# A 16-phase attention and tree-FFN kernel: the max pass 28 slots ahead of the key pass in place of 24, and own slots for three late preparations

**Trace summary.** The page is one execution under the profiler, slowest core; times in us unless marked ns, Lnnn a source line. Parts: engine busy times, 40 slices in busy tenths (PEclk is TensorE's granted clock), DMA queues, the critical chain, the costliest instruction groups (busy, mean ns, idle before and its releaser), DMA issues.

```text
span 1294.5 us, 18868 instructions
## 1 busy us (share of the span) xinstructions
PE 1128.0 (87%) x6160; PEld 559.3 (43%) x6160; DVE 925.2 (71%) x2599; ACT 722.7 (56%) x1457; POOL 304.7 (24%) x324
## 2 busy tenths in 40 slices
PE   5599997898997989969898899979899798898986
PEld 3133443454443454434543444435444344444444
DVE  3568685876986778857788668767698578766744
ACT  3066763666564754747556564656656465464551
POOL 3011102303241131502223022320324115252210
PEclk9599998999998999989999899989999898998988
DMA  7250400405013040322204140050401303021000
GB/s 206 51 115 17 98 17 17 131 1 131 2 54 110 18 99 1 92 73 55 61 1 138 27 114 1 6 158 1 114 2 43 105 18 98 1 62 38 18 1 33
DMA packets 67121, 75.33 MB, mean 58 GB/s; under 512 B 12464, under 2 KB 52816, under 8 KB 67024
## 3 DMA queue, kind: packets, MB, share of 16 engines
q1 hardware_dynamic: 66960, 74.09, 21.5%
q0 software_dynamic: 64, 0.03, 0.0%
HBM read 12.45 MB, written 4.19 MB: 13 GB/s over the span
## 4 chain that ended last, share of the span: by engine, by line
PE 51%; DVE 17%; SPq 8%; DMA 8%; issue 7%; ACT 4%; POOL 2%; DVEq 0%; POOLq 0%; ACTq 0%
PE ps_work L1180 13%; PE ps_out L1097 11%; PE ps_key L1073 10%; PE ps_max L1051 9%; DVE neg_max L812 6%; PE ps_work L1205 5%; DMA q_stack<-shift_rows 5%; SPq L454 3%; SPq L478 3%; DMA x_kept<-x_moved 3%; ACT probs L720 2%; PE ps_work L1151 2%; SPq L480 2%; DVE scratch L995 1%; DVE scratch L965 1%
## 5 line engine op out<-in xcount | busy, mean ns | idle before, releaser
L720 ACT ACTIVATE probs<-ps_key 128x512 f32<-128x512 f32 (+3 forms) x1024 | 514.4, 518 | 487.9 <-PE ps_key L1073 483.7
L812 DVE TENSOR_REDUCE neg_max<-ps_max 128x1 bf16<-128x512 f32 x512 | 338.9, 685 | 155.6 <-PE ps_max L1051 155.1
L1073 PE MATMUL ps_key<-q_stack,k_stack 97*128 97x512 bf16 (+3 forms) x1024 | 362.7, 357 | 89.3 <-DMA q_stack<-shift_rows 78.0
L1051 PE MATMUL ps_max<-k_stack,q_stack 96*128 96x512 bf16 (+3 forms) x1024 | 364.5, 359 | 31.1 <-DVE neg_max L812 13.6
L808 DVE CUSTOM_DVE_ANT_0 ps_max<-ps_max,mask_b 128x128 f32<-128x128 f32 (+3 forms) x512 | 248.5, 503 | 135.8 <-PE ps_max L1051 133.6
L1097 PE MATMUL ps_out<-probs,v_ones 128*32 128x512 f32 (+3 forms) x2048 | 241.2, 544 | 0.6 <-POOL probs L625 0.6
L1051 PEld LDWEIGHTS ps_max<-k_stack,q_stack 96*128 96x128 bf16 x1024 | 101.3, 99 | 297.0 <-DVE neg_max L812 111.4
L625 POOL TENSOR_SCALAR_AFFINE_SELECT probs<-probs 128x512 f32<-128x512 f32 x128 | 82.8, 647 | 506.1 <-ACT probs L720 505.5
L1073 PEld LDWEIGHTS ps_key<-q_stack,k_stack 97*128 97x128 bf16 x1024 | 102.3, 100 | 221.1 <-DMA q_stack<-shift_rows 87.7
L647 POOL TENSOR_TENSOR rstd<-variance,minus_half 128x4 f32<-128x4 f32 (+1 forms) x34 | 33.2, 975 | 297.4 <-DVE variance L920 266.6
L1151 PE MATMUL ps_work<-ident,scratch 128*128 128x128 f32 x384 | 67.2, 305 | 35.9 <-DVE scratch L937 22.9
(11 more groups left out here) (83 smaller groups left out, 1213.0 us busy)
## 6 DMA issues: line engine op xcount, KB each, us to landing
k_stack<-k_part SPq DMA_DIRECT2D x48, 256.0 KB
q_stack<-q_part SPq DMA_DIRECT2D x48, 256.0 KB
k_stack<-k_part SPq DMA_DIRECT2D x96, 128.0 KB
q_stack<-q_part SPq DMA_DIRECT2D x96, 128.0 KB
x_in<-in_x SPq DMA_DIRECT2D x8, 512.0 KB, 4.1
q_stack<-shift_rows SPq DMA_DIRECT2D x256, 1.0 KB, 1.7
x_again<-in_x SPq DMA_DIRECT2D x8, 512.0 KB, 4.0
x_moved<-x_plain SPq DMA_DIRECT2D x7, 512.0 KB, 3.4
```

The source lines that it names most:

```text
L720: act.activation(probs[step % RING][:, j, q0:T], ps_key[slot % 2][:, 0:T - q0], ACT.Exp, scale=SCALE).then_inc(on["exp_done"], 1)
L812: dve.tensor_reduce(out=dst, in_=src, axis=AX_X, op=ALU.max, negate=True)\
L1051: pe.matmul(dst[:, 0:keys], q_stack[n % 2][0:SPLIT_ROWS, h, P * qt:P * qt + P], k_stack[n % 2][0:SPLIT_ROWS, h, 0:keys], start=True, stop= ...
L1073: pe.matmul(ps_key[slot % 2][:, 0:T - q0], k_stack[n % 2][0:STACK_ROWS, h, P * kb:P * kb + P], q_stack[n % 2][0:STACK_ROWS, h, q0:T], star ...
```

**Old kernel.**

| | before |
|---|---|
| time, median of 3 (lowest to highest) | 1295.37 us (1293.68 to 1297.98) |
| the profiled execution: its time, its span | 1296.21 us, 1294.5 us |
| PE (TensorE matmuls) busy | 1128.0 us, 87% |
| DVE (VectorE) busy | 925.2 us, 71% |
| ACT (ScalarE) busy | 722.7 us, 56% |
| POOL (GpSimd) busy | 304.7 us, 24% |
| mean granted clock of TensorE | 0.931 of full |
| chain that ended last, by engine | PE 51%, DVE 17%, SPq 8%, DMA 8%, issue 7%, ACT 4% |
| of it, the shift rows' DMA | `DMA q_stack<-shift_rows` 5%, `SPq L454` 3% |
| of it, the copy of `keep` | `DMA x_kept<-x_moved` 3% |

**Task.**

```python
# x: (8, 512, 256) float32; 16 heads of 16; every layernorm has no weights
x = x + attn_a(layernorm(x))      # plain softmax attention with biases
x = x + ffn(layernorm(x))         # 255 sigmoid gates, product of 8 levels -> 256 leaves -> leaf values
x = x + attn_b(layernorm(x))      # rotary embedding on q and k, causal softmax attention
x = x + ffn(layernorm(x))         # the same ffn

# attention, for each of 8 batch elements
scores = einsum('bnhd,bmhd->bhnm', q, k) / sqrt(16)     # causal: masked above the diagonal
attn   = softmax(scores, axis=-1)
out    = einsum('bhnm,bmhd->bnhd', attn, v)
x + out @ out_w.T + out_b
```

**Modification.**

`LEAD` goes from 24 to 28: each unit of the max pass, the transpose of a group's maxima and the sending of the shift rows come four slots earlier. The sends move from slots 10, 26, 42 and 58 to slots 6, 22, 38 and 54, and the max pass of the next phase begins at slot 36 in place of 40. The preparations of phases 1, 3 and 15, whose x comes out of the last FFN steps just ahead, had their early steps clamped to slot 0 and the others at the slots of the tables; now the steps in `LATE` have slots of their own, and all other steps come 9 slots later than before. Phase 3's layernorm then reads `x_plain` itself in place of the copy `x_moved`.

```diff
-LEAD = 24
+LEAD = 28
...
+LATE = {
+    ("moments", 0): ((), 0), ("moments", 1): ((), 1), ("spread", 0): ((), 1), ("normalize", 0): ((), 3),
+    ("normalize", 1): ((), 4), ("turn_normed", 0): ((6,), 7), ("turn_normed", 1): ((7,), 8),
+    ("heads_k", 0): ((9, 10), 10), ("heads_k", 1): ((11, 12), 12), ("heads_q", 0): ((15, 16), 16),
+    ("heads_q", 1): ((20, 20), 20), ("values", 0): ((26, 27), 28), ("values", 1): ((43, 45), 46),
+}
+LATE_BY = 9
+
...
+def prepare_work(m):
+
+    for step, i, slots, slot in PREPARE_CAUSAL if causal(m) else PREPARE_PLAIN:
+        if not ready_late(m):
+            yield slots, slot, step, i
+        elif (step, i) in LATE:
+            yield *LATE[step, i], step, i
+        else:
+            yield slots, slot + LATE_BY, step, i
...
     for m in range(max(n + 1, 1), min(n + 3, PHASES)):
-        for step, i, slots, slot in PREPARE_CAUSAL if causal(m) else PREPARE_PLAIN:
-            slots, slot = [(max(at, 0) if ready_late(m) else at) + SLOTS * (m - 1 - n) for at in slots], \
-                (max(slot, 0) if ready_late(m) else slot) + SLOTS * (m - 1 - n)
-            if 0 <= slot < SLOTS:
-                yield slots, slot, step, i, m
+        for slots, slot, step, i in prepare_work(m):
+            if 0 <= slot + SLOTS * (m - 1 - n) < SLOTS:
+                yield tuple(at % SLOTS for at in slots), slot % SLOTS, step, i, m
...
-            return x_in if not causal(m) else x_moved if m < PHASES - 1 else x_plain
+            return x_in if not causal(m) else x_plain if ready_late(m) else x_moved
...
-                elif n >= m or m == PHASES - 1:
+                elif n >= m or src is x_plain:
```

**Forecast.** The prediction took TensorE to bound the kernel, standing still for the shift rows' transfer. Its terms, -43 - 15 - 25 - 18 + 18 + 1 + 10 = -72 us, gave 1223 us, range 1200 to 1256 us.

**Effect.** Change in run time: -4.0%.

The kernel after takes 1246.58 us (median of 4, 1240.59 to 1249.58), against 1296.67 us before (median of 4): a ratio of 0.9604 with a 95% interval of 0.9552 to 0.9656, which is 50 us less. The prediction was 1223 us, in a range of 1200 to 1256 us. The profiled execution took 1240.59 us, with a span of 1238.8 us and a granted clock of 0.961 (0.931 before).

The account below looks back on a forecast made before the run.

Parts of the forecast that it names:

- the late preparations: Preparations running late cost TensorE most of 22.9 us, behind a whole layernorm; six slots between remove some 18 us.
- the five long waits: Phases with keep: shift rows sent behind its copy stall slot 32 by 8.60 us; sending at slot 22 removes about 43 us.
- The clock: Stretch after each of five stalls: granted clock stays up without the stall, 3 us each, 15 us in all.
- The stacked q: low_q, still issued behind the copy, is needed at slot 36, not 40: 2 us of new wait in each of five phases.
- the layernorms' stalls: First transpose stood directly behind a whole layernorm, up to 8.7 us at once; some 18 us go.
- a late q: Two late causal preparations end nine slots later: 4 us of new wait in each.
- the terms without the own slots: Gains 43, 15 and 25 us; costs 10 us for q, 1 us for four units ahead of phase 0, 10 us for VectorE.
- The 17 shorter waits for the rows: Other waits for shift rows, 35 us, about 2 us each: four more slots, some 4 us, remove 25 us.
- a denser VectorE: VectorE, now denser, gives back some 10 us of the gain.

**Why the prediction was right on the gain and wrong on the late preparations.**

**The cause.** The kernel is 50 us faster (1296.67 to 1246.58 us) because the maxima's rows now reach `q_stack` before the key pass needs them: 78.0 us of TensorE's waits for them, 22 of them, went to none. The larger LEAD alone took 68 us off (1228.63 us, ratio 0.9466, interval 0.9423 to 0.9508). The other half of the change, own and later slots for the preparations of phases 1, 3 and 15, set beside it, gave 18 us of that back.

**Two halves of the gain of the larger lead.** The prediction put the five long waits (8 to 10 us each, in the phases in which SyncE issues a copy of x and must see it land before it goes on) down to SyncE's order and the others to too little lead, and that was right. This copy of x is `keep`, and it is queued at slot 23 of phases 4, 6, 8, 10 and 12. With LEAD 26 the sends still stood behind the copy of keep; the five waits stayed at 6.6 to 9.0 us, and 34 us were gained (ratio 0.9744, 0.9707 to 0.9780), nearly all in the phases without the copy, of which the five from 3 to 11 went from 356.3 to 331.6 us. With LEAD 24 and only the copy moved behind the send, 32 us were gained (ratio 0.9747, 0.9705 to 0.9788), nearly all in the five phases with it, which went from 410.8 to 375.1 us. LEAD 28 does both at once, as its send at slot 22 steps in front of the copy at slot 23. That 34 and 32 us come so near to its 68 us is partly chance: it also brings a new wait, below, and with LEAD 28 alone the five phases with the copy became only 21.3 us shorter (389.5 us), against 27.3 us in the five between (329.0 us).

What holds the rows is a wait of SyncE ahead of their issue. With LEAD 26 VectorE began to transpose them at 382.96 us, for 0.20 us, and they left at 393.64 us, after the copy, issued at 383.34, had landed. In the kernel before, the same rows were transposed here and left at 404.61 us:

```profile
396.21 0.20 DVE L823 STREAM_TRANSPOSE shift_rows<-neg_max 128x32 bf16<-128x32 bf16 x1
```

These are the lines of SyncE's own waits for that copy (total us, times, longest us), first before and then after the change:

```profile
SPq L530 <- DMA x_kept<-x_moved: 38.5, 6, 8.2
```

```profile
SPq L547 <- DMA x_kept<-x_moved: 22.9, 6, 4.6
```

So the hold itself became shorter too. Before, the copy stood directly behind ten DMAs of the stacked q (issued from 387.17 us, 6.96 us of issuing), after the change behind four; that these ten made it slow to land was not tested apart. The Trainium skill says in "DMA: Bandwidth & Descriptors", section "Anatomy of one DMA — SWDGE (gpsimd) path", that DMA engines do not wait on semaphores, and that any such wait happens on the issuing sequencer before dispatch. The trace agrees, here for DMAs that SyncE issues: the rows' DMAs were dispatched only when its wait had ended.

**The clock.** The prediction counted 15 us for matmuls that no longer run slowly behind the five long stalls. TensorE's busy time for the same 6160 matmuls fell from 1128.0 to 1113.4 us, 14.6 us, but that the two numbers agree is luck. In the five phases with the long stalls it fell by 3.3 us only (363.0 to 359.7 us), as the clock now fell behind the new waits for q (0.63 from 401.20 to 405.00 us, behind the one of phase 4); in the five phases between it fell by 12.3 us (322.3 to 310.0 us). This is phase 5, one of these, first before and then after (length, then PE, PEld, DVE, ACT, POOL busy, granted clock, DMA share, GB/s):

```profile
444.20:516.00 71.80, 64.91 (x387) 34.20 (x384) 55.07 (x170) 40.38 (x91) 17.45 (x22) 0.95 0.23 53
```

```profile
432.70:498.50 65.80, 61.79 (x387) 32.57 (x385) 55.19 (x165) 39.94 (x90) 17.46 (x22) 1.00 0.25 57
```

It held one wait for the rows, of 3.01 us, and became 6.0 us shorter: 2.9 us of idle time and 3.1 us of busy time, with the clock at 0.95 before and at 1.00 after. Not all of the 3.1 us can be put down to that wait, which ended at 464.13 us. The clock was at 0.85 from 466 to 476 us, right behind it, and once more at 0.81 from 503 to 512 us, where TensorE had only waited for VectorE, 0.82 us at most at a time. In all five phases between, 17.8 us of waits for the rows went, and the phases became 27.3 us shorter.

**The stacked q was mis-sized.** The prediction saw that the last part of q (low_q) stays behind the copy while the max pass needs it four slots sooner, but allowed 2 us for each of five phases, 10 us in all. It measured 3.02, 4.52, 4.50, 3.98 and 4.47 us, 20.5 us. One reason shows in phase 4: the prediction put the slot in which q is needed at about 408 us, 46 us into that phase of the kernel before, and TensorE now reached it 42 us into the phase and then waited. With the copy moved behind low_q these waits were gone and the kernel took 1216.45 us, so that they and what followed them cost 30 us. The copy had not lost its power to block; it blocked the next thing in the queue.

**The own slots failed as a step.** The prediction gave them 18 us less for the layernorms' stalls and 8 us more for a late q, so 10 us of gain. In truth they cost 18 us beside LEAD 28 (1228.63 to 1246.58 us, with ratios of 0.9466 and 0.9604 whose intervals do not meet; between the two profiled executions it is 10.7 us), and gave only some 5 us at LEAD 24 (ratio 0.9959, 0.9928 to 0.9990). Both terms were off. The stall that they remove is real, 8.7 us in phase 2, but phase 2 with own slots at LEAD 24 was only 4.9 us shorter, as smaller waits took its place, none above 1.3 us. And the causal preparations, nine slots later, reach the start of the max pass at slot 36 too late. This is phase 14 after the change (start, duration):

```profile
1109.01 4.07 SPq L495 DMA_DIRECT2D k_stack<-k_part  x6
1113.62 8.00 SPq L495 DMA_DIRECT2D q_stack<-q_part  x12
...
1125.81 0.29 PE L1068 MATMUL ps_max<-k_stack,q_stack 96*128 96x128 bf16 x1 [6.50 <-DMA q_stack<-q_part]
```

Twelve DMAs of q go out in one run, 8.00 us of issuing alone, and TensorE waits 6.50 us; in phase 2 it is 6.86 us. With the own slots kept for the plain preparation of phase 1 alone, phases 2 and 14 took 82.0 and 73.4 us in place of 89.8 and 79.2 us, and the kernel 1228.35 us. So the loss lies in the two causal ones. It is more than wait against wait: in phase 2 LEAD 28 alone stalls 8.8 us for the layernorm and not at all for q, and is still 5.2 us shorter than after the change, which stalls 6.86 us for q. These are the windows of phase 2 (columns as above), first with LEAD 28 alone and then after the change:

```profile
198.68:283.31 84.63, 74.43 (x393) 35.69 (x392) 64.97 (x171) 51.23 (x94) 22.79 (x18) 0.94 0.18 57
```

```profile
200.69:290.51 89.82, 76.39 (x394) 34.43 (x392) 63.56 (x171) 51.23 (x94) 20.77 (x17) 0.96 0.18 54
```

TensorE was idle 3.2 us longer and busy 2.0 us longer. Beside the wait for q the changed kernel has 6.4 us of smaller waits for VectorE and ScalarE in this phase, LEAD 28 alone 1.2 us. Why its matmuls took 2.0 us more at no lower a mean clock stays open.

**What the forecast of 1223 us missed by 23.6 us**, then: the late preparations, counted as a gain of 10 us, were a loss of 18 us, which is 28 us. Against that LEAD alone was worth 68 us, where the terms without the own slots (43 + 15 + 25 - 10 - 1 - 10) came to 62 us, although the five waits for q, one of them, were 10.5 us larger than allowed for.

That these terms came so near is partly luck, as the time went elsewhere than they say. For the five phases with the copy they add up to 48 us less (43 + 15 - 10); those phases became 23.5 us shorter (410.8 to 387.3 us), as the new waits were twice as large and the clock gave back little. The 17 shorter waits for the rows, 35 us in all, were counted with 25 us; they went to none, and the five phases between alone became 27.3 us shorter. The 10 us set aside for a denser VectorE stand against 8.6 us more of the max pass's waits for its reductions (20.6 to 29.2 us); with LEAD 28 alone they grew by 3.0 us.

The Trainium skill says in "DMA: Bandwidth & Descriptors", section "Issuing engines are not separate DMA queues", that starting DMAs from several engines only saves the sequencer's time to start them, "usually small relative to the DMA itself". Here that time was on the path, as SyncE's issuing makes up 8% of the chain that ended last before the change, and it was not small for the rows: one of their DMAs of 1 KB took SyncE some 0.6 us (2.46 us for four), where it took 1.7 us (median) from issue to landing.

**What to carry to other kernels.**

When a consumer waits for a small transfer, look in the trace for when its data were ready and when it was issued: if a gap lies between, ask what blocks the queue. Here two slots more of lead took 3 us off five such waits of 42.9 us together, and the two slots that passed the blocking copy took the rest. Moving the copy behind the urgent transfer gave as much (32 us) as two slots of lead did elsewhere (34 us). Four slots, with the copy moved behind all that is urgent, gave the least time of all (1216.45 us), and that with the costly own slots still in place; without them it was not run. And when one change pulls a deadline nearer by four slots, don't push the producers of that same deadline nine slots back in it; measure the parts apart.

**What the hardware showed unexpectedly.**

- Two slots more of lead, from 24 to 26, shortened the five long waits from 42.9 us together to 39.9 us only; passing the copy in SyncE's order, at 28, took them to none.
- Short waits cost more than themselves. In the five phases between those with the copy (3, 5, 7, 9 and 11), 17.8 us of waits of TensorE went and 27.3 us with them, 12.3 us of it as matmuls that took less time; in phase 5 the granted clock rose from 0.95 to 1.00.
- The copy of 512 KB within the core took 7.6 us (median) from issue to landing before the change and 4.6 us after it, with 3.8 us where it was moved behind the send at LEAD 24.
- SyncE's time to issue depended little on size: some 0.6 us for a DMA of 1 KB (2.46 us for four), some 0.67 us for one of 128 KB (8.00 us for twelve). Stacking q and k of phase 15 took 16.1 us of issuing (4.01, 4.07 and 8.00 us).
